# Heads stacked in four classes of 32 turned columns, with the content part going through DRAM (attention and mixture of experts on one core)

## The chip, the cores and the metric

The kernel runs on one core of a Trainium2 chip. The metric is the device time of one launch in microseconds (us); the time before is the median of three runs. TensorE (PE) multiplies and turns, VectorE (DVE), ScalarE (ACT) and GpSimd (POOL) work elementwise, and SyncE (SP) issues most of the DMA transfers. Each engine takes its instructions in the order in which they are written; semaphores order the engines among each other.

## What is computed

Sixteen sequences of 256 rows by 128 columns are normalised; the sum of the input, an attention block and a mixture of eight experts with a shared expert is returned. The change touches the attention's queries and keys alone:

```python
kv_c = rms(x @ W_kv) * g_kv                    # 32 columns
q_c  = x @ W_q                                 # 64 columns
q_content, k_content = q_c @ W_qdec, kv_c @ W_kdec      # 16 heads of 8
q_rope, k_rope = rope(q_c @ W_qrope), rope(x @ W_krope)  # 16 heads of 32
q = concat(q_content, q_rope); k = concat(k_content, k_rope)   # 16 heads of 40
attn = softmax(causal(q @ k.T * scale)); out = attn @ v @ W_o
```

Float32 operands are split into a high and a low part, and a product of two numbers is taken as high times high, high times low and low times high. For the scores the three products are one matmul: for each head, q is stacked as (high, high, low) and k as (high, low, high) over 3 x 40 = 120 partitions.

## The kernel before

A first stage runs the attention, the routing and the splitting of the experts' weights; a second one runs the experts (31 passes of 512 rows). The first stage is a loop over turns b = -3 to 16, each of 16 steps s = 0 to 15, written out by hand for every engine. Turn b mixes work on several sequences: the scores with softmax of sequence b (`head_scores`, heads 10 to 15 of sequence b-1 in steps 0 to 5, then heads 0 to 9 of b), the maxima of b+1 (`scores_for_max`, `head_max`: from step 10 of turn b, one head a step, until step 9 of turn b+1), and projections and turning of q and k of b+2. PE takes a step's parts in this order: scores, maximum, values, the turned units, projections.

- Projection and rotation (`project`, `rotate`, `turned`, `add_turned`): for each of the four "orders" (q rows 0, q rows 1, k rows 0, k rows 1), at steps 4, 7, 10 and 13, PE writes 16 heads of 40 (q) or 32 (k) columns into banks 0 and 1, DVE multiplies by cosine and sine, POOL adds. The content of k, and the values, are copied by ACT from bank 0.
- Turning (`turn_rotated`, `part_heads`, `take_low`): each order is turned in two halves of three transposes (a transpose covers three heads, 120 columns) into one of three rotating banks; ACT copies the high part to `hs`, DVE subtracts it and writes `ls`. The steps are in `TURNED_AT`: q of b+2 at steps 9, 10, 12 and 13, the first k order of b+2 at 15 and at step 0 of the next turn, the last k order of b+1 at steps 2 and 3 of turn b.
- Stacking (`restack`): a transposed column block holds three heads under each other, so the heads fall into three groups i (heads 0 to 5, 6 to 10, 11 to 15) at partitions 40 i to 40 i + 39. SP copies each group three times, from `hs` and `ls` to the stacks in `QK`: 18 transfers a sequence, each of 40 partitions and 5 or 6 KB in each. `QK` is kept twice, for even and odd sequences; `hs` and `ls` once for q and once for k.
- SP's order in turn b: the parts of the normalised input, then k0, q2, k1, k2 of sequence b+1 (k0 waits for the last k half at step 3; q2 and what follows wait until the scores of sequence b-1 no longer need the stack, step 5), the experts' weights (turns -2 to 6), then q0 and q1 of b+2.
- `part_heads` waits, before it overwrites `hs` for q, until all three q groups of the sequence before have landed. So ACT at step 9 of turn b waits for q2 of sequence b+1.
- `scores_for_max` at heads 0, 6 and 11 waits for the q and k group that begins there.

In the sections below "the last k unit" is the turning of the last k order at steps 2 and 3, and "step 10" is where the maxima of the next sequence begin.

Of the kernel before, what the change touches and what calls it, by code (L numbers as in the profile page):

```python
# [15 lines left out]
P = 128  # L16
# [12 lines left out]
KQ = 3 * D  # L29
# [8 lines left out]
INIT = 1 + 1 + 1 + 2 + 4  # L38


HEADS_OF = (range(0, 6), range(6, 11), range(11, 16))
TG = H // 3 + 1
HP = 3 * TG

# [8 lines left out]
TURNED_AT = {9: (2, 0, 0), 10: (2, 0, 1), 12: (2, 1, 0), 13: (2, 1, 1), 15: (2, 2, 0), 0: (1, 2, 1),  # L53
             2: (1, 3, 0), 3: (1, 3, 1)}
# [13 lines left out]
PROJ_UNITS = 4 * NT  # L68


def units_at(s):

    units = [(1, ("m", s - MAX_AT)) if s >= MAX_AT else (0, ("m", s - MAX_AT + H))]
    if s in TURNED_AT:
        ahead, order, half = TURNED_AT[s]
        units.append((ahead, ("t", order, half)))
# [18 lines left out]
FREE_NO = {k: sum(UNIT_AT[i][1][0] in "mt" for i in range(k % B_BANKS, k + 1, B_BANKS)) for k in UNIT_AT}  # L95
# [55 lines left out]
def build(nc, x, W_kv, g_kv, W_kdec, W_vdec, W_q, W_qdec, W_krope, W_qrope, W_o,  # L151
# [4 lines left out]
    rows_d = nc.dram_tensor("expert_rows", (ROWS, C), F32).ap()  # L156
    outs_d = nc.dram_tensor("expert_outs", (NB * SLOTS, C), F32).ap()
    w_d = nc.dram_tensor("weight_parts", (NE, P, 2, 2 * F), F32R).ap()

    with ExitStack() as ctx:  # L160
# [17 lines left out]
        wqa = sb("wqa", [2 * RQ, H, D], F32R)  # L178
        wqb = sb("wqb", [2 * RQ, H, D], F32R)
# [5 lines left out]
        cosx = sb("cosx", [P, NT, D], F32)  # L185
# [3 lines left out]
        hs = sb("heads_high", [P, 2, TG, T], F32R)  # L189
        ls = sb("heads_low", [P, 2, TG, T], F32R)  # L190
# [3 lines left out]
        r = [sb(f"rot_{n}", [P, HP, D], F32) for n in range(2)]  # L194
# [48 lines left out]
        raw_kr = r[0][:, :, :].rearrange("p h d -> p (h d)")[:, 0:H * DR]  # L243
        raw_qr = r[1][:, :, :].rearrange("p h d -> p (h d)")[:, 0:H * DR]
# [18 lines left out]
        high_flat, low_flat = (t[:, :, :, :].rearrange("p s g t -> p (s g t)") for t in (hs, ls))  # L263
        xT = [high_flat[:, 2 * n * SLOTS:2 * (n + 1) * SLOTS].rearrange("p (a t) -> p a t", a=2) for n in range(2)]
        xb = [flat(r[n])[:, 0:SLOTS].rearrange("p (i c) -> p i c", i=4) for n in range(2)]
        ws1, ws2 = (low_flat[:, n * 2 * F:(n + 1) * 2 * F] for n in range(2))
# [42 lines left out]
        s_pfree = [sem(f"projection_bank{i}_free") for i in range(2)]  # L309
# [6 lines left out]
        s_rk = {s: [sem(f"heads_{s}{i}_stacked") for i in range(3)] for s in "qk"}  # L316
# [104 lines left out]
        def raw_no(beta, order, half):  # L421

            return 8 * beta + 2 * order + half

        def side_of(order):

            return ORDERS[order][0]


        @block.sync  # L430
        def _(sp):
# [11 lines left out]
            sp.dma_start(cosx[:, :, :], rope_v[:, :, 0:D]).then_inc(s_wr, 16)  # L443
# [64 lines left out]
            for side in "qk":  # L508
                for i in range(3):
                    sp.wait_ge(s_rk[side][i], 16 * 3 * B)  # L510
            sp.wait_ge(s_pfill, B * PROJ_UNITS)
# [89 lines left out]
        def _(pool):  # L601
# [23 lines left out]
            for n in range(2):  # L625
                nc.gpsimd.memset(r[n][:, H:HP, :], 0.0).then_inc(s_init, 1)
            nc.gpsimd.memset(wsm[:, :].bitcast(F32), 0.0).then_inc(s_init, 1)
            nc.gpsimd.memset(wqb[:, :, :].bitcast(F32), 0.0).then_inc(s_init, 1)
# [6 lines left out]
            def add_turned(beta, order):  # L635

                n = order % 2
                pool.wait_ge(s_pfree[1], 4 * beta + order + 1)
                if side_of(order) == "q":
                    pool.wait_ge(s_pfree[0], 4 * beta + order + 1)  # L640
                nc.gpsimd.tensor_tensor(r[n][:, 0:H, DC:D], r[n][:, 0:H, DC:D], t2[n][:, :, :], ALU.add).then_inc(s_rot, 1)  # L641
# [58 lines left out]
        def _(sc):  # L700
# [5 lines left out]
            def part_heads(beta, order, half):  # L706

                side, j = ORDERS[order]
                k, n = UNIT_NO[beta, ("t", order, half)], "qk".index(side)
                ps = B_PS[bank_of(k)][0:KQ, 0:TG // 2 * P].rearrange("p (g t) -> p g t", t=P)  # L710
                sc.wait_ge(s_bfill, k + 1)
                for i in range(3):
                    at_least(sc, s_rk[side][i], 16 * 3 * beta)
# [949 lines left out]
```

## Time and profile before

| | us |
|---|---|
| median of three runs (839.76 to 843.88) | 841.08 |
| the profiled execution's own time | 842.17 |
| its span, first to last instruction | 840.4 |
| first stage, until the first expert matmul | about 637 |
| expert passes, PE without a gap | 640 to 781 |

A view of the trace names an instruction by its engine and its line in the kernel, with output and input (`heads_high<-bank`). "Idle before" is the time that the engine stood before an instruction, and what it is put down to is what came last. SPq is a DMA issue on SP's queue, and its duration is how long the issue held the queue. A DMA view counts packets, megabytes, and the time that the packets took as a share of the core's 16 DMA engines.

### The profile page before, as it was taken

To read this page: it belongs to the slowest core of one execution; us is meant where nothing else is said; L and a number is where in the kernel's file an instruction comes from. 1 tells how busy PE (TensorE), PEld (TensorE's weight loads), DVE (VectorE), ACT (ScalarE), POOL (GpSimd) and SP (SyncE) were. 2 spreads that over 40 slices of the span, in tenths; PEclk is the share of its full clock that TensorE was granted. 3 is DMA by queue.
4 is the path that set the end of the run, shared out by engine and by line. 5 is a ranking of instruction groups with operands and counts; after the bars stand their busy time and mean duration, and the time that the engine had idled before them with its cause. 6 is when DMAs were issued, how large, how long until landed. Compare 5 with 4: busy or idle time off the path is not lost.

```text
span 840.4 us, 14709 instructions
## 1 busy us (share of the span) xinstructions
PE 668.4 (80%) x4646; PEld 521.3 (62%) x4646; DVE 595.6 (71%) x1632; ACT 390.1 (46%) x842; POOL 288.8 (34%) x284
## 2 busy tenths in 40 slices
PE   0456887888888888778787888878088999999996
PEld 0345665666665656556565666656056888888885
DVE  2557697777688767668785675785934777779896
ACT  0122344444453434435344353444046777777773
POOL 6452341634616254132232322326000000075574
PEclk9967799999998999999898998999689999999998
DMA  5346545456465354443343433435750577799853
GB/s 138 108 157 215 196 150 196 136 192 203 150 194 192 121 181 143 135 140 122 111 129 121 151 127 118 150 116 172 243 177 25 178 249 244 250 289 286 261 182 94
DMA packets 66051, 141.59 MB, mean 168 GB/s; under 512 B 9034, under 2 KB 34615, under 8 KB 65975
## 3 DMA queue, kind: packets, MB, share of 16 engines
q1 hardware_dynamic: 61303, 131.74, 48.4%
q0 software_dynamic: 4096, 8.40, 3.7%
q8 instruction: 38, 0.62, 0.3%
q10 hardware_dynamic: 576, 0.52, 0.2%
q14 instruction: 38, 0.31, 0.1%
HBM read 47.30 MB, written 29.88 MB: 92 GB/s over the span
## 4 chain that ended last, share of the span: by engine, by line
PE 45%; DVE 19%; DMA 13%; issue 7%; SPq 7%; POOL 6%; ACT 3%; POOLq 0%; ACTq 0%; DVEq 0%
DMA QK<-heads_low 10%; PE bank L1587 8%; SPq L472 6%; PE bank L1605 5%; POOL QK L694 4%; DVE heads_low L990 3%; PE bank L1359 3%; PE bank L1418 3%; PE bank L1342 3%; PE bank L1431 2%; PE bank L1345 2%; PE bank L1609 2%; PE bank L1434 2%; DVE mx L981 2%; PE bank L1343 2%
## 5 line engine op out<-in xcount | busy, mean ns | idle before, releaser
L981 DVE TENSOR_REDUCE mx<-bank 128x3 f32<-128x384 f32 x256 | 141.6, 553 | 77.2 <-PE bank L1434 76.4
L735 ACT ACTIVATE prob<-bank 128x384 f32<-128x384 f32 x256 | 125.7, 492 | 131.4 <-PE bank L1345 129.9
L641 POOL TENSOR_TENSOR rot<-rot,t 128x512 f32<-128x512 f32 x64 | 82.5, 1291 | 227.0 <-DVE t L973 226.9
L714 ACT ACTIVATE heads_high<-bank 120x384 fp32r<-120x384 f32 x128 | 63.0, 494 | 159.1 <-PE bank L1418 90.4
L694 POOL DMA_INDIRECT QK<-expert_outs,out_at x64 | 65.1, 1017 | 180.1 <-DMA expert_outs<-prob 161.5
L990 DVE TENSOR_TENSOR heads_low<-bank,heads_high 120x384 fp32r<-120x384 f32 x128 | 70.6, 552 | 70.9 <-ACT heads_high L714 69.7
L1431 PE MATMUL bank<-QK 120*128 120x256 f32 x256 | 99.5, 389 | 26.0 <-DVE heads_low L990 20.4
L1285 DVE TENSOR_TENSOR QK<-vaug,QK 128x512 fp32r<-128x512 f32 x124 | 86.4, 698 | 40.0 <-ACT QK L827 37.5
L1342 PE MATMUL bank<-QK 122*128 122x256 f32 x256 | 92.1, 360 | 3.8 <-DMA QK<-mT 3.5
L1418 PE MATMUL bank<-ident,rot 128*120 128x128 f32 x384 | 72.4, 304 | 27.4 <-DVE mx L981 13.1
L1434 PE MATMUL bank<-mask_qk,identb 128*128 128x256 bf16 x256 | 77.1, 301 | 0.0
L1432 PE MATMUL bank<-QK 120*128 120x256 f32 x256 | 76.3, 298 | 0.0
L1345 PE MATMUL bank<-identb,mask_qk 128*128 128x256 bf16 x256 | 76.0, 297 | 0.0
L1431 PEld LDWEIGHTS bank<-QK 120*128 120x128 f32 x256 | 55.6, 217 | 31.2 <-DVE heads_low L990 23.4
L1343 PE MATMUL bank<-QK 122*128 122x256 f32 x256 | 74.8, 292 | 0.0
L1418 PEld LDWEIGHTS bank<-ident,rot 128*120 128x120 f32 x384 | 47.2, 150 | 42.7 <-DVE mx L981 17.7
L674 POOL DMA_INDIRECT expert_rows<-xn,place_of x64 | 64.0, 1001 | 13.5 <-issue 13.0
L1587 PE MATMUL bank<-heads_high,wb 128*128 128x512 f32 x276 | 68.6, 397 | 0.0
L821 ACT ACTIVATE vaug<-bank,xn 128x512 f32<-128x512 f32 x92 | 63.0, 687 | 2.5 <-PE bank L1587 0.4
L1342 PEld LDWEIGHTS bank<-QK 122*128 122x128 f32 x256 | 52.6, 205 | 8.1 <-DMA QK<-mT 4.4
L1587 PEld LDWEIGHTS bank<-heads_high,wb 128*128 128x128 f32 x276 | 50.1, 188 | 9.3
L1432 PEld LDWEIGHTS bank<-QK 120*128 120x128 f32 x256 | 53.5, 209 | 0.1
(222 smaller groups left out, 1403.9 us busy)
## 6 DMA issues: line engine op xcount, KB each, us to landing
QK<-heads_high SPq DMA_DIRECT2D x128, 200.0 KB
wb<-weight_parts SPq DMA_DIRECT2D x46, 512.0 KB, 4.8
QK<-heads_high SPq DMA_DIRECT2D x64, 240.0 KB
QK<-heads_low SPq DMA_DIRECT2D x64, 200.0 KB
weight_parts<-wb SPq DMA_DIRECT2D x18, 512.0 KB, 5.8
QK<-heads_low SPq DMA_DIRECT2D x32, 240.0 KB
rot<-expert_rows SPq DMA_DIRECT2D x23, 256.0 KB, 4.4
expert_outs<-prob SPq DMA_DIRECT2D x23, 256.0 KB, 4.8
```

The lines of the kernel that those rows point to most:

```text
L694: nc.gpsimd.indirect_dma_start(out=gy[:, t, k, :], out_offset=None, in_=outs_d[0:READY[q] * SLOTS, :], in_offset=bass.IndirectOffsetOnAxis ...
L735: act_f(prob[:, h % P_SLOTS, :], ST_PS[h % 2][:, P:4 * P], ACT.Exp, scale=SCALE).then_inc(s_exp, 1)
L981: V.tensor_reduce(mx[:, 0:3, h], B_PS[bank_of(k)][:, 0:3 * P].rearrange("p (a c) -> p a c", a=3), AX.X, ALU.max).then_inc(s_bfree[bank_of( ...
L990: V.tensor_tensor(ls[at], B_PS[bank_of(k)][0:KQ, 0:TG // 2 * P].rearrange("p (g t) -> p g t", t=P), hs[at], ALU.subtract).then_inc(s_bfree ...
L1342: mm(ps[:, 0:T], k[:, P:T], q, start=True, stop=False, skip_group_check=True)
L1343: mm(ps[:, T:2 * T], k[:, 0:P], q, start=False, stop=False, skip_group_check=True)
L1345: mm(diag, mask_qk[:, :], identb[:, :].unsqueeze(1).to_broadcast([P, 2, P]), start=False, stop=True, skip_group_check=True).then_inc(s_st, 1)
L1418: ins = nc.tensor.transpose(B_PS[bank_of(k)][0:KQ, g * P:(g + 1) * P], rows[:, at:at + KQ], ident[:, :])
L1431: mm(ps[:, 0:T], q[:, P:T], kk, start=True, stop=False, skip_group_check=True)
L1432: mm(ps[:, T:2 * T], q[:, 0:P], kk, start=False, stop=False, skip_group_check=True)
L1434: mm(diag, identb[:, :], mask_qk[:, :].unsqueeze(1).to_broadcast([P, 2, P]), start=False, stop=True, skip_group_check=True).then_inc(s_bfi ...
L1587: ins = mm(banks[c][:, :], w[:, part * F + c * P:part * F + (c + 1) * P], xT[m % 2][:, a, :], start=(i == 0), stop=(i == 2))
```

## The change

- The heads now fall into four classes of four heads; only the 32 rotated columns of a head are turned. A transpose covers four heads (128 columns), so an order is one unit of four transposes instead of two of three; the weights are laid out so that head 4 i + g lies in class i.
- The content (8 columns a head) is no longer projected with the rest. At step 5 PE computes it already turned (`project_content`: three matmuls of 256 columns into a rotating bank), ACT and DVE part it into high and low (`content`), SP stores it three times to a DRAM buffer (`store_content`, kept twice) in the order of the stacks, and in the next turn two transfers (`stack_content`) load the 24 content rows of all 16 heads for q and for k.
- One transfer stacks q and k of a class and a part together: 12 transfers of 32 partitions by 2 x 4 KB a sequence (`stack_heads`). All of them, q's too, wait for the last k unit, which is now at step 2.
- q's high and low buffers are kept twice, so `part_heads` for q waits for the stacking of the sequence before the previous one.
- SP's order in turn b: parts, classes 0, 1 and 2 of b+1, the content of b+1, class 3, the content store of b+2, the experts' weights. `scores_for_max` waits for the content at head 0, and for class i at head 4 i.
- The values are projected for both row halves at step 5 and copied by one ACT instruction. The set-up splits the weights in fewer instructions.

```diff
-HEADS_OF = (range(0, 6), range(6, 11), range(11, 16))
-TG = H // 3 + 1
+CLASSES = P // DR
+TG = H // CLASSES
+Q_PART, K_PART = (0, 0, 1), (0, 1, 0)
-TURNED_AT = {9: (2, 0, 0), 10: (2, 0, 1), 12: (2, 1, 0), 13: (2, 1, 1), 15: (2, 2, 0), 0: (1, 2, 1),
-             2: (1, 3, 0), 3: (1, 3, 1)}
+TURNED_AT = {9: (2, 0), 12: (2, 1), 15: (2, 2), 2: (1, 3)}
+CONTENT_STEP, CONTENT_LOW_STEP, V_STEP = 5, 6, 5
+        content_d = nc.dram_tensor("content_parts", (2, PARTS * DC * H, 2, T), F32R).ap()
-        hs = sb("heads_high", [P, 2, TG, T], F32R)
-        ls = sb("heads_low", [P, 2, TG, T], F32R)
+        heads = sb("heads", [P, 6, TG, T], F32R)
+        content = sb("content", [P, 2, 2, T], F32R)
...
-            def restack(beta, side, i):
-                n, heads = "qk".index(side), HEADS_OF[i]
-                if i == 0:
-                    k = UNIT_NO[beta, ("t", 2 * n + 1, 1)]
-                    sp.wait_ge(s_bfree[bank_of(k)], FREE_NO[k])
-                at_least(sp, s_st, (beta - 2) * H + heads[-1] + 1)
-                for row, part in enumerate((hs, hs, ls) if side == "q" else (hs, ls, hs)):
-                    sp.dma_start(QK[row * D:(row + 1) * D, beta % 2, n, heads[0]:heads[-1] + 1, :].bitcast(F32),
-                                 part[i * D:(i + 1) * D, n, 0:len(heads), :].bitcast(F32)).then_inc(s_rk[side][i], 16)
+            def stack_heads(beta, i):
+                if i == 0:
+                    k = UNIT_NO[beta, ("t", ORDERS_N - 1)]
+                    sp.wait_ge(s_bfree[bank_of(k)], FREE_NO[k])
+                at_least(sp, s_st, (beta - 2) * H + (i + 1) * TG)
+                rows = heads[i * DR:(i + 1) * DR, :, :, :].rearrange("d n g t -> d n (g t)").bitcast(F32)
+                for p in range(PARTS):
+                    q, k = block_of(beta, "q", Q_PART[p]), block_of(beta, "k", K_PART[p])
+                    sp.dma_start(QK[p * DR:(p + 1) * DR, beta % 2, :, i * TG:(i + 1) * TG, :]
+                                 .rearrange("d n g t -> d n (g t)").bitcast(F32), rows[:, q:k + 1:k - q, :]).then_inc(s_rk[i], 16)
+            def store_content(beta):
+                k = UNIT_NO[beta, ("c",)]
+                sp.wait_ge(s_bfree[bank_of(k)], FREE_NO[k])
+                at_least(sp, s_ck, 32 * (beta - 1))
+                rows = content[:, :, :, :].rearrange("p n a t -> p (n a) t").bitcast(F32)
+                for p in range(PARTS):
+                    q, k = Q_PART[p], 2 + K_PART[p]
+                    sp.dma_start(content_d[beta % 2, p * HD:(p + 1) * HD, :, :].bitcast(F32), rows[:, q:k + 1:k - q, :])\
+                        .then_inc(s_cst, 16)
+            def stack_content(beta):
+                sp.wait_ge(s_cst, 16 * PARTS * (beta + 1))
+                at_least(sp, s_st, (beta - 1) * H)
+                for n in range(2):
+                    sp.dma_start(QK[PARTS * DR:KQ, beta % 2, n, :, :].bitcast(F32),
+                                 content_d[beta % 2, :, n, :].rearrange("(d h) t -> d h t", h=H).bitcast(F32)).then_inc(s_ck, 16)
...
-                    restack(b + 1, "k", 0)
-                    restack(b + 1, "q", 2)
-                    restack(b + 1, "k", 1)
-                    restack(b + 1, "k", 2)
+                    for i in range(CLASSES - 1):
+                        stack_heads(b + 1, i)
+                    stack_content(b + 1)
+                    stack_heads(b + 1, CLASSES - 1)
+                if known(b + 2):
+                    store_content(b + 2)
...
-                if known(b + 2):
-                    for i in range(2):
-                        restack(b + 2, "q", i)
...
-                for i in range(3):
-                    at_least(sc, s_rk[side][i], 16 * 3 * beta)
+                for i in range(CLASSES):
+                    at_least(sc, s_rk[i], 16 * PARTS * (beta - 1 if side == "q" else beta))
...
-                for g in range(TG // 2):
-                    at = (half * TG // 2 + g) * KQ
-                    ins = nc.tensor.transpose(B_PS[bank_of(k)][0:KQ, g * P:(g + 1) * P], rows[:, at:at + KQ], ident[:, :])
+                for g in range(TG):
+                    ins = nc.tensor.transpose(B_PS[bank_of(k)][:, g * P:(g + 1) * P],
+                                              r[j][:, g * CLASSES:(g + 1) * CLASSES, :].rearrange("p i d -> p (i d)"), ident[:, :])
+            def project_content(beta):
+                mm(ps[:, 0:T], wqc[:, 0, :], q, start=True, stop=False, skip_group_check=True)
+                mm(ps[:, 0:T], wqc[:, 1, :], q, start=False, stop=False, skip_group_check=True)
+                mm(ps[:, T:2 * T], wkv[:, 0:HD], kv, start=False, stop=True, skip_group_check=True).then_inc(s_bfill, 1)
...
-                for i, heads in enumerate(HEADS_OF):
-                    if h == heads[0]:
-                        for side in "qk":
-                            pe.wait_ge(s_rk[side][i], 16 * 3 * (beta + 1))
+                if h % TG == 0:
+                    pe.wait_ge(s_rk[h // TG], 16 * PARTS * (beta + 1))
+                if h == 0:
+                    pe.wait_ge(s_ck, 16 * 2 * (beta + 1))
```

## Rows read from the trace of the kernel before

**Rows 1.** The page: engines' busy time, and the chain that ended last by engine
```profile
PE 668.4 (80%) x4646; PEld 521.3 (62%) x4646; DVE 595.6 (71%) x1632; ACT 390.1 (46%) x842; POOL 288.8 (34%) x284
...
PE 45%; DVE 19%; DMA 13%; issue 7%; SPq 7%; POOL 6%; ACT 3%; POOLq 0%; ACTq 0%; DVEq 0%
```
**Rows 2.** Waits, whole span: who waited for whom, total us, times, longest
```profile
ACT heads_high L714 <- DMA QK<-heads_low: 63.9, 14, 11.8
```
**Rows 3.** Chain that ended last, 352 to 376 us: start, us, what
```profile
362.99 0.56 SPq L472
...
365.65 5.98 DMA QK<-heads_low
...
371.74 0.50 ACT heads_high L714
```
**Rows 4.** Timeline of ACT, 331 to 366 us: start, us, instruction, idle before
```profile
337.48 0.49 ACT L714 ACTIVATE heads_high<-bank 120x384 fp32r<-120x384 f32 x1 [4.84 <-DMA QK<-heads_low]
```
**Rows 5.** Timeline of SP, 357 to 392 us
```profile
359.18 0.74 SPq L472 DMA_DIRECT2D QK<-heads_high  x1
```
**Rows 6.** Timeline of SP, 566 to 590 us (turn 14)
```profile
569.39 0.72 SPq L472 DMA_DIRECT2D QK<-heads_high  x1
```
**Rows 7.** Timeline of PE, 574 to 581 us (turn 14, step 10)
```profile
577.57 0.36 PE L1431 MATMUL bank<-QK 120*128 120x256 f32 x1 [0.82 <-issue]
```
**Rows 8.** DMA, 59 to 65 us (stacking transfers alone): all packets by size
```profile
DMA packets 252, 1.03 MB, mean 172 GB/s; under 512 B 50, under 2 KB 50, under 8 KB 252
```
**Rows 9.** DMA, 69 to 70 us (128-partition stores), SP's queue: packets, MB, share of 16 engines
```profile
q1 hardware_dynamic: 78, 0.32, 94.1%
```
**Rows 10.** DMA, 46 to 47 us, the same
```profile
q1 hardware_dynamic: 44, 0.22, 68.9%
```
**Rows 11.** DMA, 48 to 49 us, the same
```profile
q1 hardware_dynamic: 16, 0.05, 22.6%
```
**Rows 12.** DMA, 596 to 609 us (128 partitions, 512 B pieces)
```profile
DMA packets 6077, 3.63 MB, mean 279 GB/s; under 512 B 192, under 2 KB 5681, under 8 KB 6076
```
**Rows 13.** Timeline of PE, 331 to 366 us
```profile
338.61 0.39 PE L1431 MATMUL bank<-QK 120*128 120x256 f32 x1 [2.80 <-DVE heads_low L990]
...
339.67 0.28 PE L1443 MATMUL bank<-identr,nhl 128*16 128x128 f32 x2 [0.43 <-DVE mx L981]
340.62 0.66 PE L1380 MATMUL bank<-ident,oT 128*128 128x128 f32 x2 [0.67 <-DVE heads_low L990]
```
**Rows 14.** Timeline of DVE, 331 to 366 us
```profile
356.82 0.55 DVE L990 TENSOR_TENSOR heads_low<-bank,heads_high 120x384 fp32r<-120x384 f32 x1
...
358.61 0.55 DVE L990 TENSOR_TENSOR heads_low<-bank,heads_high 120x384 fp32r<-120x384 f32 x1
```
**Rows 15.** Groups of PE, DVE and ACT, 331 to 365 us: busy us, mean ns
```profile
L1418 PE MATMUL bank<-ident,rot 128*120 128x128 f32 x24 | 4.1, 278 | 0.8 <-DVE mx L981 0.6
...
L1467 PE MATMUL bank<-wkr,wb 128*128 128x512 f32 x2 | 0.8, 396 | 0.0
...
L990 DVE TENSOR_TENSOR heads_low<-bank,heads_high 120x384 fp32r<-120x384 f32 x8 | 4.4, 554 | 5.3 <-ACT heads_high L714 5.1
...
L964 DVE TENSOR_TENSOR rot<-bank,cosx 128x512 f32<-128x512 f32 x2 | 1.4, 678 | 0.0
...
L714 ACT ACTIVATE heads_high<-bank 120x384 fp32r<-120x384 f32 x8 | 4.0, 496 | 9.4 <-DMA QK<-heads_low 4.8 <-PE bank L1418 4.5
L743 ACT ACTIVATE heads_out<-bank 128x512 f32<-128x512 f32 x2 | 1.2, 605 | 0.0
```
**Rows 16.** Busy time by stretch: busy us and count, then PEclk, DMA share, GB/s
```profile
339.20:347.00 7.80, 6.49 (x47) 4.70 (x47) 5.43 (x14) 3.15 (x9) 1.28 (x1) 0.78 0.26 82
```
**Rows 17.** Timeline of DVE, 36 to 62 us (turn -1)
```profile
49.06 0.55 DVE L990 TENSOR_TENSOR heads_low<-bank,heads_high 120x384 fp32r<-120x384 f32 x1
```
**Rows 18.** Timeline of PE, 36 to 75 us (turn -1)
```profile
65.31 0.58 PE L1431 MATMUL bank<-QK 120*128 120x256 f32 x1 [2.33 <-DVE heads_low L990]
```
**Rows 19.** Timeline of DVE, 562 to 570 us (turn 14)
```profile
567.88 0.55 DVE L990 TENSOR_TENSOR heads_low<-bank,heads_high 120x384 fp32r<-120x384 f32 x1
```

More of the change, by code:

```diff
@@ L74, in units_at @@
     if s in TURNED_AT:
-        ahead, order, half = TURNED_AT[s]
-        units.append((ahead, ("t", order, half)))
+        ahead, order = TURNED_AT[s]
+        units.append((ahead, ("t", order)))
+    if s == CONTENT_STEP:
+        units.append((2, ("c",)))
     if s in MROWS_AT:
@@ L94 @@
 UNIT_AT = {k: unit for unit, k in UNIT_NO.items()}
-FREE_NO = {k: sum(UNIT_AT[i][1][0] in "mt" for i in range(k % B_BANKS, k + 1, B_BANKS)) for k in UNIT_AT}
+FREE_NO = {k: sum(UNIT_AT[i][1][0] in "mtc" for i in range(k % B_BANKS, k + 1, B_BANKS)) for k in UNIT_AT}
 def bank_of(k):
@@ L193, in build @@
         prob = sb("prob", [P, P_SLOTS, 3 * P], F32)
-        r = [sb(f"rot_{n}", [P, HP, D], F32) for n in range(2)]
+        r = [sb(f"rot_{n}", [P, H, DR], F32) for n in range(2)]
         t2 = [sb(f"t2_{n}", [P, H, DR], F32) for n in range(2)]
@@ L308, in build @@
         s_pfill = sem("projection_bank_filled")
-        s_pfree = [sem(f"projection_bank{i}_free") for i in range(2)]
+        s_pfree = sem("projection_bank_free")
+        s_vfill = sem("values_projected")
         s_bfill = sem("stack_bank_filled")
@@ L315, in build @@
         s_hi = sem("heads_high_ready")
-        s_rk = {s: [sem(f"heads_{s}{i}_stacked") for i in range(3)] for s in "qk"}
+        s_rk = [sem(f"heads{i}_stacked") for i in range(CLASSES)]
+        s_ch = sem("content_high_ready")
+        s_cst = sem("content_stored")
+        s_ck = sem("content_stacked")
         s_ones = sem("ones_rows_set")
@@ L419, in scattered_at, with block_of @@
             return None, ()
-        def raw_no(beta, order, half):
-            return 8 * beta + 2 * order + half
         def side_of(order):
             return ORDERS[order][0]
+        def block_of(beta, side, part):
+            return 2 * (beta % 2) + part if side == "q" else 4 + part
         @block.sync
@@ L945, in rotate @@
             def rotate(beta, order, piece):
-                side, j = ORDERS[order]
-                out, half = r[j], piece
+                _, j = ORDERS[order]
+                ps = banks[1][:, :].rearrange("p (h d) -> p h d", h=H)
                 if piece == 0:
-                    earlier = (beta, ("t", order - 2, 1)) if order >= 2 else (beta - 1, ("t", order + 2, 1))
+                    earlier = (beta, ("t", order - 2)) if order >= 2 else (beta - 1, ("t", order + 2))
                     if earlier in UNIT_NO:
@@ L968, in turned @@
[L968 to L975 removed]
+                    dve.wait_ge(s_pfill, beta * ORDERS_N + order + 1)
@@ L982, in head_max, with take_low, content_low @@
                                 AX.X, ALU.max).then_inc(s_bfree[bank_of(k)], 1)
[L984 removed]
+            def take_low(beta, order):
                 side, j = ORDERS[order]
[L987 to L990 removed]
+                k = UNIT_NO[beta, ("t", order)]
+                high, low = (heads[:, block_of(beta, side, a), :, j * P:(j + 1) * P] for a in range(2))
+                dve.wait_ge(s_hi, ORDERS_N * beta + order + 1)
+                V.tensor_tensor(low, B_PS[bank_of(k)][:, :].rearrange("p (g t) -> p g t", t=P), high,
+                                ALU.subtract).then_inc(s_bfree[bank_of(k)], 1)
+            def content_low(beta):
+                k = UNIT_NO[beta, ("c",)]
+                dve.wait_ge(s_ch, beta + 1)
+                V.tensor_tensor(content[:, :, 1, :], B_PS[bank_of(k)][:, :].rearrange("p (n t) -> p n t", t=T), content[:, :, 0, :],
                                 ALU.subtract).then_inc(s_bfree[bank_of(k)], 1)
@@ L1225, in turn @@
                     if s in TURNED_AT:
-                        ahead, order, half = TURNED_AT[s]
+                        ahead, order = TURNED_AT[s]
                         if known(b + ahead):
-                            take_low(b + ahead, order, half)
+                            take_low(b + ahead, order)
+                    if known(b + 2) and s == CONTENT_LOW_STEP:
+                        content_low(b + 2)
                     if known(b - 1) and s == ADD_STEP:
@@ L1504, in turn @@
                         if known(b + ahead) and what[0] == "t":
-                            turn_rotated(b + ahead, *what[1:])
+                            turn_rotated(b + ahead, what[1])
+                        if known(b + ahead) and what[0] == "c":
+                            project_content(b + ahead)
                         if known(b + ahead) and what[0] == "n":
```

199 lines of the change are left out of this document (85 added, 114 removed).

## The prediction

> **What bounds the kernel now.** I read the page first: PE is busy for 80% of the span and DVE for 71%, but in the chain that ended last PE has only 45%, and DMA and SP's queue have 20% between them [rows 1]. So in places a transfer sets the pace. The experts' passes run without a gap on PE and no line of theirs changes, except where buffers lie; the change acts in the first stage. The waits name the place: ACT's copy of a turned unit's high part (L714) waited 14 times for a stacking transfer, 63.9 us in all [rows 2]. The chain shows one case in order: SP issues q2, its last transfer takes 5.98 us from issue to landing, and ACT goes on at 371.74 [rows 3]. One turn earlier ACT went on at 337.48, after 4.84 us of idleness [rows 4]. So a turn lasts 371.74 - 337.48 = 34.26 us, and it is a closed loop of two stretches. One is DMA: SP issues the first k0 transfer at 359.18 [rows 5], and six transfers later ACT goes on, 12.56 us. The other is work, from ACT's start at step 9 to the end of the last k unit at step 3, which lets SP issue: 34.26 - 12.56 = 21.70 us. A loop gets shorter only if one of its stretches does; work saved beside it is worth nothing. I therefore ask what loop the new order makes.
>
> **What the change removes.** q is kept twice, so ACT's wait at step 9 goes. What is late next? PE, at step 10: `scores_for_max` of head 0 now waits for class 0 and for the content. SP issues the content behind nine stacking transfers, and these start only after the last k unit, q's among them, which used to leave a turn ahead. So the new loop is: last k unit (step 2), nine transfers, two content loads, landing, PE at step 10, work until step 2 of the next turn. While PE waits there, everything behind is held: the values, the k projections, the scores of steps 11 on, and with them ACT's exponentials and DVE's maxima. Steps 3 to 9, and what the change puts into them (the content's matmuls and copies, the values), lie under that wait and cost nothing.
>
> **The new DMA stretch.** Its price comes from two stretches of the old stacking. In turn 14 k0 alone (three transfers of 240 KB) is waited for: issue at 569.39 [rows 6], PE at 577.57 [rows 7], 8.18 us. In the loop above k0 and q2 (another 600 KB) take 12.56 us. The difference, 4.38 us for 600 KB, is 1.46 us per 200 KB; so the three of 240 KB move in 5.26 us and 2.92 us are fixed (first byte and landing). How many engines move them? In 59 to 65 us 1.03 MB, five transfers of 200 KB, show 252 packets, 50 of them tiny [rows 8]: 40 rows and 10 tiny packets a transfer, one per engine I take it, so ten engines with four rows each. Transfers of 128 rows fill 94.1% of sixteen [rows 9]. I infer that rows are dealt out in equal shares: 32 rows go to 16 engines, 24 rows (the content) to 12. At the old pace per engine, 14.0 GB/s, 256 KB take 1.17 us on 16 and 384 KB take 2.34 us on 12. Sum: 2.92 + 9 x 1.17 + 2 x 2.34 = 18.1 us.
>
> The pace of an engine is the one unknown of weight. From above: while many engines were at work (0.22 MB in 68.9% of 16 us of engine time) it was 20 GB/s, in the tail of a transfer (0.05 MB in 22.6%) 13.6 [rows 10, 11], and in stores of 128 rows 21 [rows 9]. So a few of the ten engines are slowed by something that the others don't have, and that is not the engine. If 32 rows had nothing of it, sixteen engines would move 317 GB/s as in [rows 9] (256 KB in 0.83 us, twelve engines 384 KB in 1.65) or 279 as with small pieces [rows 12], and the stretch would be 13.7 or 15.1 us. If more engines brought nothing, it would be 25.3 (1.87 us and 2.80 us). I take 18.1: the tail's pace, 13.6, and the mean, 14.0, agree.
>
> The Trainium skill (SBUF — State Buffer, "Door 1: The DMA port swizzle") has a rule that speaks against this change: a transfer's speed hangs on how many of 16 ports its partitions reach, partitions p and p + 32 share one, so 32 neighbouring partitions reach eight and 24 reach six. The slow tail of the old transfers agrees with it, since 40 rows put eight rows on two of eight ports. By its figures (435 GB/s for 16 ports; my estimate 1.2 us a stack, 2.4 us a content load) the stretch would be 18.6 us and the time 7 us above my sum.
>
> **The new work stretch.** From step 11 to the end of the unit at step 2 the old turn takes 338.61 to 357.37 [rows 13, 14], 18.76 us. Off it: PE's two waits after the stall, 0.43 and 0.67 us [rows 13], since DVE and ACT are no longer held up with PE; of the halves of units at steps 12, 13, 15, 0 and 2, two fall away, and one of them was on PE's path, three transposes at 0.28 us overlapped, about 0.4. On it: the unit at step 2 is wider; ACT's copy of 128x512 takes 605 ns instead of 496, and DVE's pass 678 instead of 554 [rows 15], 0.25 us. Then step 10 itself, head 0's three matmuls and the k projection's three of 512 columns before step 11: a matmul of these takes 396 ns, overlapped with its neighbours a good half of that [rows 15], so 1.3 us as an estimate (2.3 without overlap). Sum: 18.76 - 1.1 - 0.4 + 0.25 + 1.3 = 18.8 us. PE's clock after an idle stretch is in it: 0.78 on average from 339.2 to 347, between the two levels of 1.2 and 2.4 GHz [rows 16]. The longer wait may lengthen it; I add nothing. The full saving in the units and q's projection (L1418, L990, L714 [rows 15]), some 2 us of a turn on each of PE, DVE and ACT, is mostly work that waits anyway. If on the other hand every unit of the three rotating banks cost alike, 14 units instead of 18 in this stretch, it would be 18.76 x 14/18 + 1.3 = 15.9 us.
>
> **Sum.** New turn 18.1 + 18.8 = 36.9 against 34.26: +2.6 us, in 14 turns (0 to 13) +37. PE's idle gap at step 10 is then about 6 to 7 us. Turn -1: the unit at step 2 would end at 49.06 + 0.68 = 49.7 instead of the second half's later end [rows 17], so step 11 comes at 49.7 + 18.1 + 1.3 = 69.1, not at 65.31 [rows 18], +3.8. Turn 14: the first half ends at 568.43 [rows 19], with 0.13 for the wider one 568.56, plus 18.1 is 586.7; head 0 started at 577.57 [rows 7], +9.1. In DVE's set-up 24 small splitting instructions become 8 larger ones: I take -1 (0 to -2), since the elements stay the same. Together +49 on the profiled execution's 842.2, 891; the median of the runs lies 1.1 below that execution: **890 us**.
>
> **Rivals.**
> 1. Sixteen engines run at the pace of the 128-row transfers (13.7 us). Then a turn is 32.5 us, -1.8: 14 x -1.8 - 0.6 + 4.7 - 1 = -22, about 819; with the small-piece pace (15.1 us) -0.4 a turn, +0.8 and +6.1, about 842. For it: the ten engines' joint pace of 20 GB/s each. Against it: the tail. It is the case on the faster side, and decides from a stretch of about 15 us downwards.
> 2. The work stretch shrinks by unit count (15.9 us): -0.3 a turn: -4 in the 14 turns, +3.8 and +9.1 at the ends as in my case, -1, about 849, slower by 1%. Against it: DVE's and POOL's steps between the units don't go away.
> 3. The transfers gain nothing from more engines, or the 1 KB pieces of the content load go at half pace: 22.8 to 25.3 us, 4.7 to 7.2 a turn above my case, in 16 turns some 965 to 1005. Against it: the 512 B pieces at 279 GB/s [rows 12].
> 4. The change doesn't do what it says: the ACT wait on q stays in another form, on k at step 15. Class 3 lands some 3.5 us after the content, and step 15 is five steps after PE's start at step 10, so it shouldn't bind; if it did, it would add up to 2 us a turn.
>
> **How the numbers follow.** My case (862 to 918: its turn uncertain by 1.8 us each way, in 16 turns) has 0.60, rival 1 0.20 (0.15 at its fast end, 0.05 near the old time), rival 2 0.11, rivals 3 and 4 0.09. The range of 838 to 925 leaves out rival 1's fast end and rival 3. Faster by over 0.5% (about what can be told from no change here) 0.16, within 0.5% 0.08, slower 0.76.
>
> **What would show it.** Right: no DMA wait of ACT's copy at step 9; PE idle before head 0's maximum in every turn by 5 to 8 us, released by the content's landing; 17 to 20 us between the first class-0 issue and that start; stacking transfers of 1.1 to 1.3 us. Wrong: step 10 passes without a gap (rival 1), a turn under 34 us, or stacking transfers under 0.95 us each.

## The result, and the profile after

| | median us | lowest to highest | ratio to before, 95% interval |
|---|---|---|---|
| before | 840.97 | 835.64 to 845.17 | 1 |
| after | 943.58 | 939.06 to 945.99 | 1.1218 [1.1183, 1.1253] |

The change makes the kernel slower by 12%. The prediction said slower, by 49 us; it is 103 us. The profiled execution took 942.35 us, its span is 940.6 us against 840.4, and the mean granted clock of TensorE fell from 0.920 to 0.869.

The page of after, busy time and the chain by engine, answers [rows 1]:

```profile
PE 652.5 (69%) x4502; PEld 514.3 (55%) x4502; DVE 578.4 (61%) x1472; ACT 369.3 (39%) x746; POOL 287.9 (31%) x283
...
PE 49%; issue 21%; DVE 16%; POOL 7%; DMA 3%; ACT 2%; SPq 1%; ACTq 0%; POOLq 0%; DVEq 0%
```

Every engine is busy for a smaller share, and "issue", time in which the chain shows no releaser, went from 7% to 21%. The waits of after (who waited for whom, total us, times, longest) say where; they answer [rows 2]:

```profile
PE bank L1449 <- issue: 145.9, 16, 14.9
ACT heads L735 <- PE bank L1424: 82.8, 62, 13.3
```

L1449 is the first matmul of `scores_for_max`. PE stood there 16 times, once a sequence. ACT's copy of a turned unit (now L735) waits for PE; of the 63.9 us behind a DMA in [rows 2] one wait of 0.3 us is left. The profile names no releaser for PE's wait; the next three views show it. First SP's queue in one turn of after (start, us of issuing, transfers), which answers [rows 5]:

```profile
410.61 10.83 SPq L481 DMA_DIRECT2D QK<-heads  x9
421.53 2.39 SPq L500 DMA_DIRECT2D QK<-content_parts  x2
423.97 2.30 SPq L481 DMA_DIRECT2D QK<-heads  x3
```

Then PE's starts at step 10 in this turn and the one ahead (start, us, instruction, idle before), which answer [rows 4, 7]:

```profile
391.40 0.55 PE L1449 MATMUL bank<-QK 120*128 120x256 f32 x1 [8.16 <-issue]
432.47 0.55 PE L1449 MATMUL bank<-QK 120*128 120x256 f32 x1 [10.59 <-issue]
```

PE was ready at 421.88, 0.35 us after SP began to issue the content, and the content's last 1 KB packets moved at about 431. The turn is 432.47 - 391.40 = 41.07 us: 21.86 from the first issue (410.61) to PE's start, and 19.21 of work from 391.40 to 410.61. The same turn before was 34.26, 12.56 and 21.70. Over turns 0 to 13 the mean turn went from 34.46 to 40.38 us; of the latter 20.75 are the DMA stretch (19.7 to 21.9) and 19.63 the work.

The DMA view of after, SP's queue (packets, MB, share of 16 engines), in 412 to 417 us, stacks alone, and then in 424 to 431 us, the content load and what follows it, answers [rows 8 to 11]:

```profile
DMA packets 293, 0.99 MB, mean 198 GB/s; under 512 B 50, under 2 KB 52, under 8 KB 293
...
q1 hardware_dynamic: 289, 0.99, 98.1%
...
DMA packets 1056, 1.46 MB, mean 208 GB/s; under 512 B 80, under 2 KB 908, under 8 KB 1055
...
q1 hardware_dynamic: 1025, 1.39, 90.6%
```

With sixteen engines busy 98.1% of the time the stacks move at 198 GB/s, 1.32 us for 256 KB. The content's 0.79 MB in 1 KB packets take about 6.7 us, from 424.0 to 430.7; that is an estimate, since packets of class 3 and of the stores run among them and the last of the content moved a little later.

### The profile page after: what moved, and what is told of

Same layout as the page of the kernel before. It is cut to its first block, busy times and chain, and to the rows that moved or that the text cites. A ratio compares the mean times of both kernels' runs of the same rounds, so it can differ in the third digit from the quotient of the medians.

```text
span 940.6 us, 14038 instructions
## 1 busy us (share of the span) xinstructions
PE 652.5 (69%) x4502; PEld 514.3 (55%) x4502; DVE 578.4 (61%) x1472; ACT 369.3 (39%) x746; POOL 287.9 (31%) x283
## 4 chain that ended last, share of the span: by engine, by line
PE 49%; issue 21%; DVE 16%; POOL 7%; DMA 3%; ACT 2%; SPq 1%; ACTq 0%; POOLq 0%; DVEq 0%
PE bank L1607 8%; PE bank L1625 5%; PE bank L1353 3%; PE bank L1449 3%; PE bank L1370 3%; PE bank L1452 3%; DVE mx L983 3%; PE bank L1424 2%; PE bank L1356 2%; PE bank L1629 2%; PE bank L1450 2%; PE bank L1354 2%; DMA QK<-mT 2%; DVE heads L992 2%; POOL QK L716 2%
## 5 line engine op out<-in xcount | busy, mean ns | idle before, releaser
L1449 PE MATMUL bank<-QK 120*128 120x256 f32 x256 | 103.2, 403 | 147.3 <-issue 145.9
L1449 PEld LDWEIGHTS bank<-QK 120*128 120x128 f32 x256 | 58.8, 230 | 151.5 <-issue 148.7
L1353 PE MATMUL bank<-QK 122*128 122x256 f32 x256 | 95.0, 371 | 6.5 <-ACT prob L763 3.7
L1452 PE MATMUL bank<-mask_qk,identb 128*128 128x256 bf16 x256 | 79.8, 312 | 0.0
L1450 PE MATMUL bank<-QK 120*128 120x256 f32 x256 | 78.1, 305 | 0.0
L1354 PE MATMUL bank<-QK 122*128 122x256 f32 x256 | 76.5, 299 | 0.0
L735 ACT ACTIVATE heads<-bank 128x512 fp32r<-128x512 f32 x64 | 38.3, 598 | 83.2 <-PE bank L1424 82.8
L1607 PE MATMUL bank<-heads,wb 128*128 128x512 f32 x276 | 70.0, 401 | 0.0
L1353 PEld LDWEIGHTS bank<-QK 122*128 122x128 f32 x256 | 54.2, 212 | 19.2 <-ACT prob L763 9.7
L992 DVE TENSOR_TENSOR heads<-bank,heads 128x512 fp32r<-128x512 f32 x64 | 44.0, 687 | 24.1 <-ACT heads L735 23.1
L1450 PEld LDWEIGHTS bank<-QK 120*128 120x128 f32 x256 | 56.5, 221 | 0.2
L1607 PEld LDWEIGHTS bank<-heads,wb 128*128 128x128 f32 x276 | 50.0, 188 | 10.6
L1354 PEld LDWEIGHTS bank<-QK 122*128 122x128 f32 x256 | 53.9, 211 | 2.6
L1424 PE MATMUL bank<-ident,rot 128*128 128x128 f32 x256 | 42.2, 290 | 10.0 <-POOL rot L663 8.5
```

Source lines behind the costliest of these rows:

```text
L1353: mm(ps[:, 0:T], k[:, P:T], q, start=True, stop=False, skip_group_check=True)
L1354: mm(ps[:, T:2 * T], k[:, 0:P], q, start=False, stop=False, skip_group_check=True)
L1449: mm(ps[:, 0:T], q[:, P:T], kk, start=True, stop=False, skip_group_check=True)
L1450: mm(ps[:, T:2 * T], q[:, 0:P], kk, start=False, stop=False, skip_group_check=True)
L1452: mm(diag, identb[:, :], mask_qk[:, :].unsqueeze(1).to_broadcast([P, 2, P]), start=False, stop=True, skip_group_check=True).then_inc(s_bfi ...
L1607: ins = mm(banks[c][:, :], w[:, part * F + c * P:part * F + (c + 1) * P], xT[m % 2][:, a, :], start=(i == 0), stop=(i == 2))
```

## The experiments

The theory: the whole loss is the place of the content load, behind nine stacks, in front of a PE that needs it first; the stacks' and the load's own paces set only how long it is. The rivals: the load is slow whatever its place (pieces, rows, what runs beside it); the second copy of q does nothing; the work between grew. The kernels of e1 to e5, e9 and e11 have one run each, the others 4 to 9, of which the median is given. The kernel before took 834.76 us in the round of e1 to e4, and medians of 841.05 to 841.65 in the later ones.

**The content behind class 0's stacks alone (e1).**

```diff
-                    for i in range(CLASSES - 1):
-                        stack_heads(b + 1, i)
+                    stack_heads(b + 1, 0)
                     stack_content(b + 1)
-                    stack_heads(b + 1, CLASSES - 1)
+                    for i in range(1, CLASSES):
+                        stack_heads(b + 1, i)
```

> Edit: in the DMA queue the two content loads go behind the first class's three stack transfers instead of behind nine. Nothing else changes. Theory (PE's head 0 maximum at step 10 is held by the queue in front of the content load, and by the load itself): from the first stack issue to PE's start the stretch falls from 20.8 us to about 14 (2.9 fixed, 3 stacks of 1.32, 6.7 for the content load), so PE's idle time there falls from 9 us to 2 to 3 in each of 16 turns and the kernel to about 845 us (835 to 860). Rival (the content load takes what it takes because 16 engines are shared, so whatever is issued with it slows it; then moving it ahead of class 1 to 3 lets them slow it instead): the stretch falls by 2 to 3 us only, and the kernel to about 900. Rival (the work from step 10 round to step 2 is what grew): no change, 940.

Measured: 850.08 us. In the turn from 428.86 the stretch is 441.82 - 428.86 = 12.96 us and PE's idle time 1.67, where they were 21.86 and 10.59. SP's queue and PE's start of this kernel:

```profile
428.86 2.30 SPq L481 DMA_DIRECT2D QK<-heads  x3
432.93 1.67 SPq L500 DMA_DIRECT2D QK<-content_parts  x2
434.65 10.81 SPq L481 DMA_DIRECT2D QK<-heads  x9
```

```profile
441.82 0.35 PE L1449 MATMUL bank<-QK 120*128 120x256 f32 x1 [1.67 <-issue]
```

Order alone, with all bytes and transfers kept, gives back 93 of the 103 us (against the 834.76 us of its own round, 15 us of the loss are left). The theory stands, the two rivals of this run fall. What is left shows in its waits; the maxima's rows, 16 KB, are now late for PE's `head_scores` (L1353), where after had 2.8 us in 4 waits:

```profile
PE bank L1353 <- DMA QK<-mT: 32.5, 15, 4.5
```

**No content from the third sequence on (e2).** Stores and loads return at once for sequences 2 to 15; the waits for them are capped at what the first two reach.

> Edit: the content's stores to DRAM and its loads into the stacked tiles are left out from the third sequence on (so the content rows of the scores are then those of the first two sequences); PE waits for a class's three stack transfers alone. It shows what all the rest of the change costs. Theory: PE's wait of 7.5 to 10.6 us before head 0's maximum goes, 14 times out of 16, since the first class lands some 7 us after its issue and PE comes 11 us after it: about 940 - 14 x 9 = 815, and less where the granted clock rises with it: 790 to 820. If the kernel stays above 850, the content's way through DRAM is not the main cost: then the nine stacks (for the q and k copies) or the work between bind instead.

Measured: 824.76 us, a little above the expected range. The first two sequences still load their content behind nine stacks (two waits, the longest 10.2 us, with a turn of 35.3 us between them), which the expectation had counted. In the loop after them a turn without the router's steps takes 30.7 to 32.2 us, mostly about 30.8. So all of the change but the content's way through DRAM costs nothing against before; that it is the place on this way which costs, e1 and e6 show.

**The content in runs of 16 KB (e3).**

```diff
-    content_d = nc.dram_tensor("content_parts", (2, PARTS * DC * H, 2, T), F32R).ap()
+    content_d = nc.dram_tensor("content_parts", (2, 2, PARTS * DC * H, T), F32R).ap()
...
-                                 content_d[beta % 2, :, n, :].rearrange("(d h) t -> d h t", h=H).bitcast(F32)).then_inc(s_ck, 16)
+                                 content_d[beta % 2, n, :, :].rearrange("(d h) t -> d h t", h=H).bitcast(F32)).then_inc(s_ck, 16)
```

> Edit: the content in DRAM is laid out so that one row's 16 heads lie together (16 KB in one run for each of q and k, instead of 16 pieces of 1 KB 2 KB apart); order and bytes are the same. Theory that the pieces are the price (rival 3 of the prediction): the load's 6.7 us fall to 4 or less, the stretch from 20.8 to 18, the kernel by 15 x 2.7 = 40 us to about 900. Theory that the 24 rows and what runs beside them are the price: the load keeps 6 to 7 us and the kernel its 935 to 945.

Measured: 937.55 us; the stretch is 20.20 us on average instead of 20.75. The small pieces cost 0.6 us a turn, no more.

**The classes on every fourth partition (e4).**

```diff
-                rows = heads[i * DR:(i + 1) * DR, :, :, :].rearrange("d n g t -> d n (g t)").bitcast(F32)
+                rows = heads[i:P:CLASSES, :, :, :].rearrange("d n g t -> d n (g t)").bitcast(F32)
...
-                    sp.dma_start(QK[p * DR:(p + 1) * DR, beta % 2, :, i * TG:(i + 1) * TG, :]
+                    sp.dma_start(QK[p:PARTS * DR:PARTS, beta % 2, :, i * TG:(i + 1) * TG, :]
...
-            by_class = lambda t: t.rearrange("p (g i d) -> p i g d", i=CLASSES, d=DR)
+            by_class = lambda t: t.rearrange("p (g d i) -> p i g d", i=CLASSES, d=DR)
...
```

> Edit: the rotated columns are interleaved so that a class lies on every fourth partition of the stack tile (all 128 partitions' neighbourhoods are read) and goes to every third row of the stacked tile; transfers, bytes, pieces and their number stay. VectorE's rotation works through views with 4 elements together. Theory that a transfer between 32 neighbouring partitions is held by the partitions it touches (1.32 us for 192 KB): the nine stacks fall to 0.9 to 1.0 us each in transfer, and are then held by SyncE's issue of 1.15 to 1.2 each; the stretch falls by 1 to 3 us and the kernel to 895 to 925, if the rotation keeps its duration. Theory that the engines' own pace is the limit: 1.3 us as before, and 940. If VectorE's rotation gets slower by more than half a us each, the kernel gains less than the stretch does.

Measured: 929.18 us; the stretch is 19.56 us, and VectorE's rotation keeps its 681 and 415 ns. The DMA view, 409 to 414 us, stacks alone:

```profile
DMA packets 371, 1.22 MB, mean 244 GB/s; under 512 B 66, under 2 KB 76, under 8 KB 371
...
q1 hardware_dynamic: 359, 1.21, 99.2%
```

The same sixteen engines, as busy, move 1.21 MB in the time of 0.99: 1.08 us a stack instead of 1.32. So part of the stack's price is which partitions it touches. Nine such stacks would save 2.2 us and the stretch lost 1.2; where the rest stayed was not traced. SP's issue of one fell too, in the median from 0.95 to 0.61 us: a full queue had held SP, and not SP the queue, as my expectation had it.

**q kept once again (e5).**

```diff
-                return 2 * (beta % 2) + part if side == "q" else 4 + part
+                return part if side == "q" else 4 + part
...
-                    at_least(sc, s_rk[i], 16 * PARTS * (beta - 1 if side == "q" else beta))
+                    at_least(sc, s_rk[i], 16 * PARTS * beta)
```

> Edit: one part of the change undone: q's split copies are kept once again, so ScalarE's q copy at step 9 waits for all twelve stack transfers of the sequence ahead. Theory: PE's wait at step 10 ends about when those twelve end (the content load, issued before the last three, sets it), so the second buffer hides almost nothing: the wait moves from PE at step 10 to ScalarE at step 9 and ends 1 to 2 us later, and what lies between step 9 and step 10 follows: 955 to 985 us. If the second buffer is what holds the changed kernel's turn at 40 us, then the turn grows by the old kernel's wait of about 4 us or more: over 990.

Measured: 993.08 us, outside my range. The stretch stays (20.55 us on average), but the work goes from 19.63 to 22.8 us. Waits of this kernel, and then ACT's copy in a turn in which PE had gone on at 419.38:

```profile
ACT heads L735 <- DMA QK<-heads: 177.7, 14, 17.6
PEld bank L1449 <- issue: 143.5, 16, 15.3
```

```profile
421.62 0.60 ACT L735 ACTIVATE heads<-bank 128x512 fp32r<-128x512 f32 x1 [11.48 <-DMA QK<-heads]
```

ACT goes on 2.24 us after PE, for it needs the last class too, and DVE's low part, the bank and all of ACT's later copies follow. The second copy of q is worth 50 us in this kernel; I had held it nearly worthless.

**The kernel before with q kept twice, alone (e7).** `heads_high` and `heads_low` have three blocks instead of two; the counting semaphores for q's transfers are two, by the sequence's parity.

```diff
-                    at_least(sc, s_rk[side][i], 16 * 3 * beta)
+                    at_least(sc, s_rk[stacked(beta, side)[0]][i], 16 * 3 * stacked(beta, side)[1])
...
```

> Edit: the kernel before with one part of the change alone: q's split copies (high and low) kept twice, nothing else (one weight buffer and the maxima's rows are moved to make room, same sizes). Theory: ScalarE's wait for the q transfers at step 9 (its copy stands until 12.6 us after the first issue) is gone, and PE's head 0 needs only the first three transfers; the turn falls from 34.3 to 30 to 32 us by the work alone: 785 to 815 us. Rival (a wait for another transfer, of class 0 of k at step 10 or of the k copies at step 15, takes its place): 830 to 845.

Measured: 815.48 us, ratio 0.9701 [0.9665, 0.9738], half a us above the theory's range. ACT's copy (here L724) waits for PE; behind a DMA one wait of 5.1 us is left:

```profile
ACT heads_high L724 <- PE bank L1428: 109.9, 108, 7.6
```

A turn without the router's steps takes 29.9 to 33.5 us, 31.6 on average. This one part of the change, on the old tiling, beats both kernels.

**The content class by class (e6).**

```diff
-                    for i in range(CLASSES - 1):
+                    for i in range(CLASSES):
                         stack_heads(b + 1, i)
-                    stack_content(b + 1)
-                    stack_heads(b + 1, CLASSES - 1)
+                        stack_content(b + 1, i)
...
```

> Edit: the content is loaded class by class, one transfer behind each class's three stacks (q and k together, 4 heads' runs of 4 KB, from the DRAM layout of e3), and PE waits for its own class alone. Bytes and stack transfers as in the changed kernel; SyncE issues 16 instead of 14 transfers. Theory: class 0 has landed 2.9 + 3 x 1.32 + 1.7 = 8.6 us after the first issue and PE comes 11.3 us after it, so the wait at step 10 is gone; what is left is what the kernel without content has (824.8), and some of the wait for the maxima's rows that came up in e1 (60 us in 31 waits): 825 to 840. If all four loads ahead of class 3 delay ScalarE's k copy at step 15 (it waits for all classes, some 24 us after the first issue by SyncE's issue alone), a new wait comes up there: 845 to 870. If the content load holds the loop by its work and not by its place: 900 or more.

Measured: 825.72 us, ratio 0.9835 [0.9787, 0.9883]. PE no longer waits at step 10 (0.7 us in one wait); what is left is the wait for the maxima's rows, and 8.6 us in three waits of ACT's copy for the content:

```profile
PE bank L1353 <- DMA QK<-mT: 23.5, 12, 4.1
```

**Both, by class and on every fourth partition (e8).**

> Edit: e6 and the interleaved partitions of e4 together. Theory: if no transfer holds the loop in e6 any more, faster stacks bring nothing, only a shorter wait for the maxima's rows, and VectorE's rotation views cost what they cost: within 8 us of e6. If the queue of transfers still binds e6 (the k copy at step 15), 10 to 20 us faster than e6.

Measured: 846.11 us, ratio 1.0075 [1.0044, 1.0106], 20 us slower than the former, which I had not expected. SP issues faster (0.605 us in the median instead of 0.758) and the same wait is longer; that more stands in the queue when the maxima's rows are sent is my explanation, which e10 to e12 support:

```profile
PE bank L1353 <- DMA QK<-mT: 36.3, 11, 7.4
```

That is 12.8 of the 24.8 us by which the two profiled executions differ (851.08 and 826.24); the cause of the rest stays open. Transfers that were made faster where nothing waited for them did not make the kernel faster.

**What runs beside the load (e9).** In the changed kernel SP waits for the content's landing before it issues class 3.

```diff
                     stack_content(b + 1)
+                    sp.wait_ge(s_ck, 32 * (b + 2))
                     stack_heads(b + 1, CLASSES - 1)
```

> Edit: in the changed kernel SyncE waits until the content load has landed before it issues the last class's three stacks and the content stores, so nothing of these runs beside the content load. Theory A (the content load's 6.7 us are so long because class 3's stacks and the stores run beside it, on engines and partitions it shares): the load falls to about 4.7 us as the prediction had it, the stretch from 20.8 to 18.8 us, the kernel to 905 to 920. Theory B (the load has twelve of the sixteen engines to itself and its pace is its own, by 24 rows in pieces of 1 KB): stretch and kernel stay, 20 to 21 us and 935 to 945.

Measured: 931.31 us, stretch 20.10 us. The DMA view of 418 to 424 us, in which the content load is SP's only traffic:

```profile
DMA packets 819, 0.86 MB, mean 143 GB/s; under 512 B 45, under 2 KB 800, under 8 KB 818
...
q1 hardware_dynamic: 790, 0.79, 65.3%
```

SP's queue moved 0.79 MB in these 6.0 us, 131 GB/s; the 143 of the view count other queues' packets too, most of them GpSimd's. So alone the load takes some 6.0 us, not 6.7, and about 0.7 us of it are its neighbours'; the stretch got back 0.65. Closer to theory B. This kernel also shows what releases PE: SP waits for the content's landing, and PE goes on 0.07 us after SP does (the first matmul of `scores_for_max` is L1450 here):

```profile
425.15 1.96 SPq L481 DMA_DIRECT2D QK<-heads  x3
425.22 0.55 PE L1450 MATMUL bank<-QK 120*128 120x256 f32 x1 [9.40 <-issue]
```

**The queue kept short for the maxima's rows (e10 to e12).** The kernel by classes, with SP held before class 2, or before class 3 alone, until ACT has copied the maxima's second half:

```diff
                     for i in range(CLASSES):
+                        if i == 2 and known(b):
+                            sp.wait_ge(s_mT, 2 * b + 2)
                         stack_heads(b + 1, i)
```

> Edit: e6, and SyncE holds classes 2 and 3 (stacks and content) until ScalarE has copied the second half of the maxima's rows (step 11), whose own small transfer PE waits for at step 14 in e6 (23.5 us in 12 waits). Theory: these waits go, for there is nothing queued in front of that transfer then: 805 to 820 us. If class 3 then lands too late for ScalarE's k copy at step 15 (2.9 + 8 x 1.3 us after step 11, 24 us after the first issue in a turn of 31), a new wait of 1 to 3 us a turn takes its place: 820 to 850.

> Edit: as e10, but class 3 alone is held. Theory: half of the queue in front of the maxima's rows goes, so the waits fall from 2 to about 1 us in a turn and the k copy at step 15 has 5 us more than in e10: 810 to 822 us. If the queue in front of it was short by then anyway: as e6, 823 to 828.

Measured: 854.88 us, ratio 1.0176 [1.0127, 1.0225], with class 2 held, and 806.74 with class 3 held. In the first the wait for the maxima's rows is nearly gone (3.8 us in 2 waits) and another has come, ACT's k copy at step 15 (here L737), 5.3 us a turn:

```profile
ACT heads L737 <- DMA QK<-content_parts: 79.8, 15, 7.8
```

The same gate one class later is nearly free of both.

> The kernel of e11 again, timed in rounds against the kernel before: theory 803 to 810 us, a ratio of 0.955 to 0.965; if its one time was a lucky one, it lies at e6's 825 (0.98).

Measured: 808.71 us (804.72 to 811.28), ratio 0.9615 [0.9579, 0.9652], the fastest of all. Its page and the two waits:

```profile
PE 638.2 (79%) x4502; PEld 498.8 (62%) x4502; DVE 575.5 (72%) x1472; ACT 369.6 (46%) x746; POOL 289.2 (36%) x283
```

```profile
ACT heads L737 <- DMA QK<-content_parts: 10.1, 3, 7.9
PE bank L1355 <- DMA QK<-mT: 5.9, 4, 3.0
```

## Where the prediction was right, and where it was wrong

**The mechanism was right.** ACT's wait at step 9 went, PE's at step 10 came in its place, in every turn, released by the content's landing (e9); the loop is the one that the prediction named. Moving the content forward takes most of the wait away (e1, 21.0 us left of 145.9), loading it by classes or leaving it out takes it all (e6, e2).

**The DMA stretch was too short, and that carries the miss.** It was priced at 18.1 us and measured 20.75 on average, 14 x 2.65 = 37 us. Its terms, in the turn shown, whose stretch is 21.86: nine stacks at 1.17 us were nine at 1.32, +1.4; the content load, 4.68 us, was about 6.7, +2.0; the fixed part, 2.92, is then 21.86 - 11.9 - 6.7 = 3.3, +0.4. The mean stretch is 1.1 us shorter than this turn's; on which term was not read. The failed step is the choice "I take 18.1: the tail's pace, 13.6, and the mean, 14.0, agree". It multiplied a pace per engine by sixteen, and for these stacks an engine gives 198 / 16 = 12.4 GB/s at 98.1% busy. The pace is not the engine's: on other partitions the same engines gave 244 GB/s in all (e4). Besides, the pace of 14.0 came from the difference of two stretches with unlike neighbours. GpSimd's queue (q0) in the kernel before, in 569.4 to 577.6 us, the stretch of 8.18, and in 359.2 to 371.8, the one of 12.56 (packets, MB, share of 16 engines):

```profile
q0 software_dynamic: 186, 0.39, 15.7%
q0 software_dynamic: 96, 0.20, 5.0%
```

The shorter one had more of it beside the stacks, so the difference may give their 600 KB too little time; by how much no run shows. For the content it took twelve engines at that pace, 168 GB/s, and an empty road: the load alone had 131 GB/s (e9), and beside class 3 and the stores about 117 (0.79 MB in 6.7 us). How the load's own 6.0 us divide between its 24 rows and its pieces stays open; in the stretch the 1 KB pieces are 0.6 us (e3).

By the rule of ports of the Trainium skill (SBUF — State Buffer, "Door 1: The DMA port swizzle") my estimate for a stack was 1.2 us; 1.32 was measured. For e4 the rule would have two thirds of each stack's rows use eight ports and the other third the other eight, so that my estimate from it is 1.5 times the speed. Its direction is borne out by e4, its size is not fully: 1.32 / 1.08 = 1.22 times was seen.

**The work stretch was nearly right.** 18.8 us were forecast; the sample turn has 19.21, the mean, with the turns that hold the router's steps (21.6 to 23), 19.63. That is 0.8 us a turn, less 0.2 for the old mean turn of 34.46 over the sample's 34.26. So the turn grew by 5.92 instead of 2.6, 83 us instead of 37 in 14 turns.

**The ends.** Turn -1: PE's step 11 at 70.67 against 65.31 [rows 18], forecast 69.1, +5.4 instead of +3.8. Turn 14: step 10 at 674.34 against 577.57 [rows 7]; less the 5.4 and 82.9 ahead of it this turn grew by 8.5, forecast 9.1. From there to the end +3.4, where -1 stood; no run here was made for that. Together 5.4 + 82.9 + 8.5 + 3.4 = 100.2, the difference of the spans.

**PE's clock** was named and nothing added; the runs point to about 1 us a turn. The windows of after, the wait, the 7.8 us behind it, and the first 1.5 us of these; then the 7.8 us from the same matmul on in e2, in a turn without the wait (the columns of [rows 16]):

```profile
421.90:432.47 10.57, 0.00 (x0) 0.03 (x1) 1.72 (x5) 0.63 (x2) 2.25 (x2) 0.58 0.94 220
432.50:440.30 7.80, 7.80 (x53) 6.43 (x54) 3.88 (x9) 2.61 (x6) 1.19 (x1) 0.69 0.24 81
432.50:434.00 1.50, 1.50 (x5) 1.31 (x6) 0.48 (x2) 0.00 (x0) 0.00 (x0) 0.50 0.76 244
366.95:374.75 7.80, 7.06 (x61) 5.49 (x60) 6.56 (x18) 3.47 (x8) 3.55 (x3) 1.00 0.62 144
```

PE did nothing for 10.57 us, and behind that the granted clock was at the lower of its two levels first (0.50, 1.2 GHz) and 0.69 over the 7.8 us. There PE is busy throughout and gets through 53 matmuls; in e2, at 1.00, it does 61 in 7.06 us. From head 0 of the maxima to the next first issue of class 0 this turn took 19.2 us (432.47 to 451.63), and the same stretch in e2 18.3 (366.92 to 385.18). So the wait cost about 1 us of work in a turn as well, about the size of the work's excess over the forecast, and adding nothing was not right. No run changed the clock alone.

**The rivals.** Rival 1 (all engines at full pace, 819 to 842) falls: 198 GB/s against 317. Rival 2 (the work shrinks with the number of units) falls: the work stretch was 19.63 us and not 15.9. Freed of the wait, the new kernel's turns without the router's steps take 31.0 us on average (e12) and the old tiling's 31.6 (e7), so fewer and wider units brought the loop little. Rival 3 named a stretch of 22.8 to 25.3 us; the measured one lies between it and my case, and the pieces, its second cause, are the smaller part (e3). Rival 4 (k's copy at step 15) didn't bind in the changed kernel; in the kernel by classes it does when classes 2 and 3 are held until step 11 (e10).

**What the prediction did not ask.** It counted what the double q removes and what the content adds, and no third thing. The parts come apart: q kept twice is a gain of 26 us alone on the kernel before (e7) and 50 in the changed one (e5); the content's place, with the cut into classes and the other layout that go with it, is a loss of 118, as 943.6 and 825.7 show, with the same bytes (e6).

## What to carry to other kernels

When a change lifts a wait, look for the first consumer of the same queue's later transfers, and order the queue by who needs what first: here a load that the first head needed stood behind nine that it didn't, and the order alone was worth 93 us. A load that serves sixteen heads should be cut so that the first heads wait for their own part only, and a transfer that nobody waits for yet should be held back if a small urgent one follows it. Price a transfer from rows of the same shape and the same neighbours; a pace per engine, multiplied by more engines, didn't hold here.

## What the runs showed of the hardware

- Sixteen engines, 98 to 99% busy in both cases, moved 198 GB/s between blocks of 32 neighbouring partitions and 244 GB/s when the same rows were spread over the tile: the engines' busy share does not tell whether a transfer runs at its best.
- A load of 24 rows in pieces of 1 KB had 131 GB/s with nothing of SP's beside it (e9), and about 117 with SP's next transfers beside it (after).
- SP's issue of one stack took 0.95 us in the median when the stacks moved at 198 GB/s and 0.61 at 244 (after, e4): the time of an issue followed the queue.
- PE waited up to 7.4 us for a 16 KB transfer of ACT's queue while SP's traffic ran (e8). With SP's last class held until ACT had copied its rows, the waits fell from 23.5 us in 12 to 5.9 in 4 (e6, e12): the two queues are not independent.
